# Order of loads, stores, gathers and gate diagonals in a selective-scan and mixture-of-experts layer on eight cores

### Which function is being tuned?

```python
x = hidden_states                                   # (8, 4096, 1024)
xn = layernorm(x)
# s: selective scan
xz = einsum('bld,ed->ble', xn, in_proj_w)           # 2048 channels: x half, z half
x_, z = silu(dwconv4(x half)), silu(dwconv4(z half))
dtr, Bm, Cm = split(x_proj(x_), [64, 16, 16])
delta = softplus(dt_proj(dtr) + dt_proj_b)
h_t = exp(delta_t * A) * h_(t-1) + delta_t * x_t * B_t    # 1024 channels x 16 states
y_t = sum_n(h_t * C_t) + D * x_t
s = einsum('bld,ed->ble', concat(y, z), out_proj_w)
# g: gate from a mixture of experts, top 2 of 8, and a shared expert
w, idx = top2(sigmoid(xn @ gate_W) * route_scale);  w = w / w.sum()
e = sum over the two of w * (gelu(xn @ W1[e] + b1[e]) @ W2[e] + b2[e])
g = silu(e + gelu(xn @ Ws1 + bs1) @ Ws2 + bs2)
out = x + s * g
```

### What does the change do?

- On SyncE the load of tile t+1 comes ahead of the store of tile t-1. On GpSimd the gathers of tile t+1 come ahead of the adding transfer of tile t-1.
- ScalarE activates the z part of tile t+1 after the gate of tile t. VectorE makes a tile's gate diagonals (dg) ahead of the tile's step part, not within the product of the tile before.
- The first xT and the shared weights are loaded in step 8, xT first, and the pieces begin in step 9. The store of an expert result follows two pieces later, not one. Some weight casts move by a step.
- In steps 0 to 7 the loads of x for the next step come ahead of the store of the transposed rows.
- At the start the identity is loaded after the first tile of x; the second and third window of input weights wait for statistics of tiles 3 and 5.

```diff
-PIECE_FROM, PIECE_TO = 8, 42
+PIECE_FROM, PIECE_TO = 9, 42
-CAST_AT = {1: [0], 2: [1], 3: [2], 4: [3], 5: [4], 6: [5], 7: [6], 8: [7, 8], 9: [9], 10: [10], 11: [11],
-           12: [12], 13: [13, 14], 14: [15], 15: [16, 17], 20: [18], 24: [19]}
+CAST_AT = {1: [0], 2: [1], 3: [2], 4: [3], 5: [4], 6: [5], 7: [6], 8: [7], 9: [8], 10: [9, 10], 11: [11],
+           12: [12, 13], 13: [14], 14: [15], 15: [16], 16: [17], 20: [18], 24: [19]}
...
-        rest = spread(NPC - 1, PIECE_FROM + 1, PIECE_TO)
-        pieces = {PIECE_FROM: ([0], [])}
-        for k in rest:
-            pieces[k] = tuple([j + 1 for j in half] for half in rest[k])
+        pieces = spread(NPC, PIECE_FROM, PIECE_TO)
...
+        def sp_shared(sp):
+            sp.wait_ge(*at_nrm(NT - 1))
...
+            sp.wait_ge(*at("b1d"))
+            sp_xT(sp, 0)
+            for nm, src in (("w1", "w1_d"), ("w2", "w2_d")):
+                sp.wait_ge(*at("cw_" + nm, 8))
+                sp.dma_start(out=sb[nm + "a"][:, :], in_=ap[src][1024:1152, :]
+                             ).then_inc(*up16(nm + "sh"))
+
         def sp_piece(sp, j):
-            if j == 0:
-                sp.wait_ge(*at_nrm(NT - 1))
...
-                sp.wait_ge(*at("b1d"))
-                for nm, src in (("w1", "w1_d"), ("w2", "w2_d")):
-                    sp.wait_ge(*at("cw_" + nm, 8))
-                    sp.dma_start(out=sb[nm + "a"][:, :], in_=ap[src][1024:1152, :]
-                                 ).then_inc(*up16(nm + "sh"))
-                sp_xT(sp, 0)
             if j + 1 < NSH:
                 sp_xT(sp, j + 1)
-            if j >= 1:
-                sp_yo(sp, j - 1)
+            if j >= 2:
+                sp_yo(sp, j - 2)
...
         def program_sp(sp):
             sp_x(sp, 0)
+            sp.dma_start(out=sb["idb"][:, :], in_=ap["c_id"]).then_inc(*up16("k_idb"))
             sp_x(sp, 1)
-            sp.dma_start(out=sb["idb"][:, :], in_=ap["c_id"]).then_inc(*up16("k_idb"))
...
+                if s == PIECE_FROM - 1:
+                    sp_shared(sp)
                 if s == TILE_FROM - 1:
+                    sp_yo(sp, NPC - 2)
                     sp_yo(sp, NPC - 1)
...
                 for t in tile_items(s, 0):
+                    if t + 1 < NT - 3:
+                        sp_tile_load(sp, t + 1)
                     if t >= 1:
                         sp_tile_store(sp, t - 1)
-                    if t + 1 < NT - 3:
-                        sp_tile_load(sp, t + 1)
-                for i in pairs_of(s):
-                    sp_xtt(sp, i)
                 for i in pairs_of(s + 1):
                     for t in (2 * i, 2 * i + 1):
                         sp_x(sp, t)
+                for i in pairs_of(s):
+                    sp_xtt(sp, i)
...
                 for t in tile_items(s, 1):
-                    sp_tile_store(sp, t - 1)
                     if t + 1 < NT - 3:
                         sp_tile_load(sp, t + 1)
+                    sp_tile_store(sp, t - 1)
...
         def act_tile(act, t):
             if t == 0:
                 act_zs(act, 0)
-            act_zs(act, t + 1)
...
             op.then_inc(*up("sg", t))
+            act_zs(act, t + 1)
...
         def dve_tile(dve, t):
             p = t % 2
-            dve_dg(dve, t + 1)
...
+            for t in tile_items(s, 1):
+                dve_dg(dve, t)
+            for t in early_tiles(s):
+                if t % 2 == 0:
+                    dve_dg(dve, t)
...
+            for t in early_tiles(s):
+                if t % 2 == 1:
+                    dve_dg(dve, t)
...
         def dve_gap4(dve, s):
+            for t in tile_items(s + 1, 0):
+                if t >= 1:
+                    dve_dg(dve, t)
...
             gp_win(gp, 0)
-            gp_win(gp, 1)
...
+            gp.wait_ge(*at("bst", 3))
+            gp_win(gp, 1)
+            gp.wait_ge(*at("bst", 5))
             gp_win(gp, 2)
...
                 for t in tile_items(s, 0):
+                    gp_y01(gp, t + 1)
                     if t >= 1:
                         gp_residual(gp, t - 1)
-                    gp_y01(gp, t + 1)
...
                 for t in tile_items(s, 1):
+                    gp_y01(gp, t + 1)
                     gp_residual(gp, t - 1)
+                for t in early_tiles(s):
                     gp_y01(gp, t + 1)
-                for t in early_tiles(s):
                     gp_residual(gp, t - 1)
-                    gp_y01(gp, t + 1)
```

More of the change, by code:

```diff
@@ L449, in sp_z @@
                              "p (k t) -> p k t", k=2)).then_inc(*up16("zst%d" % h, cc, j))
-        def sp_piece(sp, j):
-            if j == 0:
-                sp.wait_ge(*at_nrm(NT - 1))
[L454 to L459, removed]
-                sp.wait_ge(*at("b1d"))
-                for nm, src in (("w1", "w1_d"), ("w2", "w2_d")):
-                    sp.wait_ge(*at("cw_" + nm, 8))
-                    sp.dma_start(out=sb[nm + "a"][:, :], in_=ap[src][1024:1152, :]
-                                 ).then_inc(*up16(nm + "sh"))
-                sp_xT(sp, 0)
+        def sp_shared(sp):
+            sp.wait_ge(*at_nrm(NT - 1))
+            sp.wait_ge(*at("ip", 0, 15))
+            sp.wait_ge(*at("wics3"))
+            sp.wait_ge(*at("xtw"))
+            sp.wait_ge(*at("xts0", NP - 2))
+            sp.wait_ge(*at("xts1", NP - 1))
+            sp.wait_ge(*at("gl", NT - 1))
+            sp.wait_ge(*at("b1d"))
[4 more added lines that the diff above has]
+                             ).then_inc(*up16(nm + "sh"))
+        def sp_piece(sp, j):
             if j + 1 < NSH:
                 sp_xT(sp, j + 1)
-            if j >= 1:
-                sp_yo(sp, j - 1)
+            if j >= 2:
+                sp_yo(sp, j - 2)
         def sp_xT(sp, j):
```

### Where does the old version spend its time?

The page is one execution under the profiler, slowest core; times in us unless marked ns, Lnnn a source line. Parts: engine busy times, 40 slices in busy tenths (PEclk is TensorE's granted clock), DMA queues, the critical chain, the costliest instruction groups (busy, mean ns, idle before and its releaser), DMA issues.

```text
span 2595.5 us, 27185 instructions; the slowest of 8 cores (2513.1 to 2595.5 us)
## 1 busy us (share of the span) xinstructions
PE 1575.4 (61%) x8005; PEld 769.1 (30%) x8005; DVE 1972.6 (76%) x1283; ACT 1565.2 (60%) x2442; POOL 927.0 (36%) x357
## 2 busy tenths in 40 slices
PE   2543242220778686677877878576666767565656
PEld 1321121110334343333444444232222223221222
DVE  4168596691898799598889888778788897976676
ACT  1444252330888589697998899675655475635452
POOL 1018042161000236455567466513323324232432
PEclk8766675655889898888898989887787888877777
DMA  9659798988357835878658665944555445543443
GB/s 161 122 171 108 100 141 86 181 163 133 94 111 154 218 125 163 220 232 220 238 186 256 218 217 173 213 167 139 134 158 145 111 107 147 150 103 81 114 105 89
DMA packets 211952, 399.27 MB, mean 154 GB/s; under 512 B 78584, under 2 KB 135416, under 8 KB 197570
## 3 DMA queue, kind: packets, MB, share of 16 engines
q1 hardware_dynamic: 174946, 217.25, 33.0%
q0 software_dynamic: 36864, 180.30, 30.9%
HBM read 331.98 MB, written 116.22 MB: 173 GB/s over the span
## 4 chain that ended last, share of the span: by engine, by line
DMA 25%; DVE 19%; issue 18%; ACT 16%; PE 11%; POOL 4%; another core or an unknown queue 3%; SPq 3%; DVEq 0%; ACTq 0%; POOLq 0%
PE P L353 11%; DVE W L1580 10%; DMA xf<-x 5%; ACT dA L1154 5%; DMA yzt<-yz_d 4%; DMA xo<-x 3%; DVE W L1607 3%; DMA w2a<-w_d,ixw 3%; DMA w2b<-w_d,ixw 2%; DMA xw<-xnt_d 2%; POOL xg L1842 2%; ACT L1154 2%; POOL xs_d L1835 1%; DMA xs_d<-xn,ixs 1%
## 5 line engine op out<-in xcount | busy, mean ns | idle before, releaser
L1580 DVE TENSOR_TENSOR_SCAN W<-dA,W 128x2055 bf16<-128x2055 f32 x256 | 1133.2, 4434 | 125.4 <-ACT dA L1154 110.0
L1154 ACT ACTIVATE dA<-delta,aneg 128x512 f32<-128x512 f32 x1024 | 653.7, 711 | 215.9 <-DVE W L1580 211.8
L353 PE MATMUL P<-W,idb 128*128 128x512 bf16 x1024 | 279.8, 434 | 145.7 <-DVE W L1624 145.7
L1624 DVE TENSOR_TENSOR W<-W,Cb 128x8192 bf16<-128x8192 bf16 x64 | 283.2, 4426 | 7.8 <-DVE hcar L1617 2.0
L1607 DVE TENSOR_TENSOR W<-u,Bb 128x8192 bf16<-128x8192 bf16 x64 | 282.7, 4418 | 5.7 <-DMA Bb<-bc_d 5.7
L353 PE MATMUL P<-xw,wic 128*128 128x512 bf16 (+1 forms) x960 | 226.5, 392 | 75.7 <-DMA xw<-xnt_d 35.6
L1835 POOL DMA_INDIRECT xs_d<-xn,ixs x64 | 168.1, 2627 | 269.9 <-DVE base L1442 254.0
L1842 POOL DMA_INDIRECT xg<-xs_d,ixx x78 | 252.5, 3237 | 21.1 <-issue 20.2
L1842 POOL DMA_INDIRECT y<-y_d,ixy x64 | 247.9, 3874 | 17.3 <-issue 17.3
L353 PE MATMUL P<-wo,yzt 128*128 128x512 bf16 x960 | 240.2, 414 | 11.1 <-ACT yzt L1219 7.0
L353 PE MATMUL P<-w2a,hT 128*128 128x512 bf16 x560 | 156.3, 430 | 110.3 <-DMA w2a<-w_d,ixw 64.9
(11 more groups left out here) (177 smaller groups left out, 2130.5 us busy)
## 6 DMA issues: line engine op xcount, KB each, us to landing
wic<-wic_d SPq DMA_DIRECT2D x112, 384.0 KB
y_d<-yo SPq DMA_DIRECT2D x55, 512.0 KB
w_d<-w_w POOLq DMA_DIRECT2D x18, 1024.0 KB, 27.1
xf<-x SPq DMA_DIRECT2D x32, 512.0 KB
Bb<-bc_d SPq DMA_DIRECT2D x8, 2048.0 KB
Cb<-bc_d SPq DMA_DIRECT2D x8, 2048.0 KB, 14.2
yzt<-yz_d SPq DMA_DIRECT2D x28, 512.0 KB, 6.2
xo<-x POOLq DMA_DIRECT2D x28, 512.0 KB
```

Source lines behind the costliest of these rows:

```text
L353: return pe.matmul(out, lhsT, rhs, start=first, stop=last, skip_group_check=True)
L1154: op = act.activation(apv(sb["dA"], ((k % 3) * 4 + m) * WS + 1, [[1, T]]), sb["delta"][:, (s % 2) * T:(s % 2 + 1) * T], AF.Exp, scale=sb[" ...
L1580: dve.tensor_tensor_scan(w, apv(sb["dA"], (k % 3) * 4 * WS, [[1, 4 * WS - 1]]), w, 0.0, ALU.mult, ALU.add).then_inc(*up("sc", k))
L1624: dve.tensor_tensor(w, w, apv(sb["Cb"], 0, [[T, NST], [1, T]]), ALU.mult).then_inc(*up("hc", s))
```

### How fast was the old version?

| what | value |
|---|---|
| time, median of 2 runs | 2593.0 us (2575.34 to 2610.66) |
| profiled execution, its own time | 2597.07 us |
| its span on core 1, the slowest | 2595.5 us |
| spans of the eight cores | 2513.1 to 2595.5 us |
| busy: TensorE, VectorE, ScalarE, GpSimd | 61%, 76%, 60%, 36% |
| DMA moved over the span | 399.27 MB |

### Faster or slower?

The changed kernel took 2359.75 us (median of two runs, 2355.74 and 2363.76) against 2593.0 us before: a ratio of 0.91 with a 95% interval of 0.8826 to 0.9375. The spans of its eight cores are 2317.9 to 2354.2 us. In some executions the four cores of one die had a lower granted clock (0.72 to 0.78 against some 0.80); the slow ones of these are left out of the times compared, and where cores 4 to 7 of a profile had it, the first four are given as well.

A forecast was written before the change was run, and what follows sets the result against it. The prediction took VectorE to set the pace where it is fed, with its idle time to be won back. Its terms: 2593 - 80 - 55 - 20 - 5 + 5 = 2438 us, given as 2440 us, range 2385 to 2525 us.

The forecast's parts named there:

- Tile stage: In the 800 us tile stage: about 160 us of VectorE idle time can come back; half taken, 80 us.
- TensorE's wait for the gate diagonals: In the tile stage: TensorE stood 90 us for gate diagonals, overlapping ScalarE's 210 us wait for yzt; no separate gain forecast.
- Loads of x ahead of a store: Loads of xf, 64 us of waits, leave ahead of a store; with DMA engines 80% busy, 20 us back.
- The 84 us wait for the first xT: Near 560 us: xT, issued first and needed one step later, has 35 to 40 us to land; 55 us back.
- way to a slower end: DMA engines bound the first 700 us; xT's wait moves on, windows and stores delay; about 2660 us; slower by over 2%: 0.03.
- Later expert stores: Storing expert results later was claimed to be worth 5 us.
- the start: At the kernel's start, the held window loads were claimed to cost 5 us.

### Why the prediction's direction was right and its size too small

The forecast was 2440 us with a range of 2385 to 2525 us; measured were 2359.75 us. The main cause of the gain is a loop in the tile stage that ran through SyncE's queue, and the change cuts it: the store of a tile, which waits for VectorE's product and the adding transfer, stood ahead of a load, and that load's activation stood ahead of the gate that the next product needs. Putting the load ahead of the store, and nothing else, took steps 42 to 63 from 778 to 688 us and the kernel from 2550.2 to 2465.4 us; the whole change takes these steps to 655 us.

- **Tile stage, forecast 80 us, measured 123 us in steps 42 to 63 and 11 us behind them: the step that failed.** The mechanism was named rightly. The size was taken as half of VectorE's idle time, on the ground that the waits for load and diagonals overlap and that carries, exponentials and TensorE would keep part of it. They kept little: VectorE's idle time fell from 154 us (783 less 629) to 27 us (655 less 628), so 127 us came back, 82%. The timeline of before could have hinted at it: in the turn of 18.65 us shown there, each wait is the consequence of another, and VectorE stood 8.16 us. With that loop cut, the next limit was VectorE's own work of 629 us, which the same trace shows; after the change VectorE is busy 96% of these steps.
- **TensorE's wait for the gate diagonals, 90 us, was named as a second wait that overlaps with the first. It lay wholly inside the loop.** Made early alone, they left the stage at 778 us and took 7 us off its tail; added to the load order they brought 4 us (688 to 684 us, one run), while TensorE's wait went to the gathered rows. With load, activation and diagonals moved the stage took 682 us, and 655 us in the changed kernel, where the gathers too stand ahead of the adding transfer. That these 27 us are the gathers' is argued from the 61 us wait for them that is gone; whether load and gathers would do without the diagonals was not tried.
- **Loads of x ahead of a store, forecast 20 us, measured 53 us in steps 0 to 8.** The order was named rightly, but the gain was cut down because the DMA engines were 80% busy (read from 500 to 700 us; in steps 0 to 8 their share was 0.90). Alone, this edit took the steps to 318 us, against 359 to 370 us where it was absent on the same chip. The busy share was no ceiling: 0.85 at 143 GB/s became 0.93 at 161 GB/s. The Trainium skill's page "Perfetto Trace Analysis", section "Identifying the Most-Contended Engine", advises to judge DMA by the use of HBM rather than by occupancy, since 16 engines make occupancy misleading; the shares agree in so far as 0.90 went with 130 GB/s in the kernel before and 0.85 with 143 GB/s with the tiles' load order moved.
- **The 84 us wait for the first xT, forecast 55 us back, measured 21 us.** What failed here is that a step of lead was taken as time enough to land. Half of the way to a slower end that the prediction named came true: the wait moved a step on. Not xT but what SyncE issued behind it came last: on the profiled core the first shared weight took 73.3 us to land and a 12 KB store behind both weights 63.9 us, and ScalarE, with the exponentials behind, stood until that store was done. With four casts put off, they landed in 36.5 and 30.6 us and the held step fell from 71.6 to 35.1 us. The prediction counted one cast less and not the four that GpSimd issued at 543 and 564 us, while these transfers ran. Nor were the two weights all that xT waited for in the kernel before: they had landed by 595 us, xT only at 643 us, and three casts were issued at 596 us. A step of lead is worth a step only if the transfers it competes with are not started in that step too.
- **Later expert stores (5 us) and the start (-5 us)** came to 4 us over steps 10 to 42 and 1 us up to step 0; neither was tried alone.

The terms forecast add up to 155 us, the stretches to 213 us (medians over cores of the profiled executions), the times to 233 us. That loads of x brought 33 us more and the first xT 34 us less than forecast is luck: the two misses cancel, and what is left is the tile stage. Of the last 20 us no run shows the cause; in the profiled executions the slowest core lay 41 us above the median core before and 12 us after.

### What carries over to other kernels?

Where a load stands behind a store in one issue queue, look for the loop that it closes, and read its turn from the timeline. What cutting it can bring is bounded by the stage's time less the busy time of the next busiest engine, not by a share of the waits: here 154 us, of which the load order alone brought 90 us and the whole change 127 us. Several waits inside one loop are one gain, so that taking away one of them that does not close it can bring nothing. A transfer issued early needs its rivals for the DMA engines moved as well, a small store behind it in the queue can be the one that is waited for, and the busy share of those engines is no proof that they are full.

### What did the runs show of the hardware beyond what was expected?

How long one and the same transfer takes to land differed by a factor of three: the first shared weight (1026 KB) took 24.8 us in the kernel before, 73.3 us after the change and 36.5 us with four casts put off, on the slowest core of each profile. Over the cores these are 20.1 to 26.8, 39.4 to 79.9 and 36.0 to 41.1 us. The xT behind the weights in the kernel before, half as large, took 77.9 us (median of two). Size said little: a 12 KB store issued behind both weights took 63.9 us, and the next from the same buffer (8 KB), issued when they had landed, 4.5 us. And the share in which the 16 DMA engines count as busy rose from 0.90 to 0.99 in steps 0 to 8 while the rate rose from 130 to 152 GB/s. Why the first weight landed sooner in the kernel before than with the casts put off, and what sets the rate in steps 0 to 8, was not tried.
